# Last layer of a four-layer attention kernel: residual by identity products, weighted values on 64 columns, split output projection

**Profiler page.** How to read it: one execution, slowest core, us unless ns; L and a number is a source line. 1 busy time by engine, 2 the same in 40 slices (tenths; PEclk the granted TensorE clock), 3 DMA queues, 4 the chain that set the end, 5 groups by cost and what they waited for, 6 DMA issues and landing times.

```text
span 403.7 us, 8673 instructions; the slowest of 8 cores (402.2 to 403.7 us)
## 1 busy us (share of the span) xinstructions
PE 395.2 (98%) x3173; PEld 340.4 (84%) x3173; DVE 276.5 (68%) x605; ACT 246.4 (61%) x594; POOL 93.6 (23%) x137
## 2 busy tenths in 40 slices
PE   7999999999999999999999999999999999999996
PEld 7888898988998889898898988978866978767695
DVE  2668788776777677687687754663695675698522
ACT  4566676566577475566666563853685765699510
POOL 0612173431435051361532432000100400100000
PEclk9999999999999999999999999999999999999999
DMA  7899998856543305962743453399850599900000
GB/s 174 249 307 246 228 321 181 282 142 186 167 134 106 105 2 134 319 191 89 208 138 124 124 190 106 85 291 300 296 155 4 143 297 262 304 6 3 0 3 23
DMA packets 15389, 66.86 MB, mean 166 GB/s; under 512 B 1434, under 2 KB 2684, under 8 KB 9076
## 3 DMA queue, kind: packets, MB, share of 16 engines
q1 hardware_dynamic: 15078, 65.94, 55.9%
q10 hardware_dynamic: 270, 0.37, 0.4%
HBM read 66.06 MB, written 0.25 MB: 164 GB/s over the span
## 4 chain that ended last, share of the span: by engine, by line
PE 89%; DVE 6%; ACT 2%; DMA 1%; issue 1%; SPq 0%; ACTq 0%
PE bank_proj L304 13%; PE bank_proj L305 13%; PE bank_proj L306 13%; PE bank_o L821 5%; PE bank_x L304 4%; PE bank_o L313 4%; PE bank_s L313 4%; PE bank_x L306 4%; PE bank_x L305 4%; PE bank_t L808 2%; PE bank_o L975 2%; DVE piece_low L1428 2%; PE bank_s L951 2%; PE bank_proj L934 2%; DVE ps L1645 1%; PE bank_x L986 1%
## 5 line engine op out<-in xcount | busy, mean ns | idle before, releaser
L1428 DVE TENSOR_TENSOR piece_low<-raw,piece_high 128x512 fp32r<-128x512 f32 x123 | 84.6, 721 | 8.1 <-ACT piece_high L1140 6.8
L1140 ACT CAST piece_high<-raw 128x512 fp32r<-128x512 f32 x123 | 71.6, 619 | 7.8 <-DMA raw<-in_block 6.2
L1869 POOL TENSOR_SCALAR p<-p,rinv 112x376 f32<-112x376 f32 x32 | 39.2, 1225 | 146.0 <-DVE rinv L1556 146.0
L304 PE MATMUL bank_proj<-ctxT_high,piece_high 128*128 128x376 f32 (+1 forms) x140 | 47.9, 342 | 1.0 <-DVE piece_low L1428 1.0
L306 PE MATMUL bank_proj<-ctxT_high,piece_low 128*128 128x376 f32 (+1 forms) x140 | 47.3, 338 | 0.0
L305 PE MATMUL bank_proj<-ctxT_low,piece_high 128*128 128x376 f32 (+1 forms) x140 | 47.3, 338 | 0.0
L304 PE MATMUL bank_proj<-vblock_high,ctxT_high 128*128 128x512 f32 x108 | 42.7, 395 | 0.0
L305 PE MATMUL bank_proj<-vblock_low,ctxT_high 128*128 128x512 f32 x108 | 42.3, 392 | 0.0
L306 PE MATMUL bank_proj<-vblock_high,ctxT_low 128*128 128x512 f32 x108 | 42.2, 391 | 0.0
L1428 DVE TENSOR_TENSOR vblock_low<-raw,vblock_high 128x512 fp32r<-128x512 f32 x39 | 31.6, 822 | 11.3 <-ACT vblock_high L1140 11.3
L1180 ACT ACTIVATE kT_high<-bank_proj,cols 128x375 fp32r<-128x375 f32 x32 | 18.4, 574 | 33.0 <-PE bank_proj L306 33.0
(11 more groups left out here) (268 smaller groups left out, 912.2 us busy)
## 6 DMA issues: line engine op xcount, KB each, us to landing
raw<-in_block SPq DMA_DIRECT2D x32, 1024.0 KB, 7.4
raw<-in_qw SPq DMA_DIRECT2D x7, 1024.0 KB, 8.3
raw<-in_m0up SPq DMA_DIRECT2D x4, 1024.0 KB, 5.8
raw<-in_m1up SPq DMA_DIRECT2D x4, 1024.0 KB, 9.9
raw<-in_block SPq DMA_DIRECT2D x8, 256.0 KB, 4.3
row<-in_rows SPq DMA_DIRECT2D x8, 224.0 KB, 11.9
raw<-in_qw SPq DMA_DIRECT2D x4, 256.0 KB, 4.7
raw<-in_l1q SPq DMA_DIRECT2D x1, 1024.0 KB, 12.5
```

What stands on the lines that cost most here:

```text
L304: pe.matmul(out, sh, mh, start=first, stop=False)
L1140: nc.scalar.copy(split_piece(u)[0], raw_piece(u)).then_inc(w_high, 1)
L1428: nc.vector.tensor_tensor(low, raw_piece(u), high, ALU.subtract).then_inc(w_split, 1)
L1869: nc.gpsimd.tensor_scalar(p[:, n % 2, 0:SKB], p[:, n % 2, 0:SKB], rinv[:, n % 2:n % 2 + 1], None, ALU.mult).then_inc(p_normed, 1)
```

**Starting point.**

- time, median of 3 runs: 405.68 us (405.12 to 405.96)
- profiled execution, its own time: 405.51 us
- its span, slowest core: 403.7 us (all cores 402.2 to 403.7)
- granted TensorE clock, all cores: 0.999 to 1.0 of full
- PE, PEld busy: 98%, 84% of the span
- DVE, ACT, POOL busy: 68%, 61%, 23%
- chain that ended last: PE 89%, DVE 6%, ACT 2%, DMA 1%
- cast of 128x512 into a high part (L1140, ACT), mean: 619 ns
- subtraction of 128x512 for a low part (L1428, DVE), mean: 721 ns
- last fortieth of the span, PE busy: 0.6

**Computes.**

```python
# layer 2, end
out = out @ Wo + bo
x = out + hidden_state
mu = mean(x); var = mean((x - mu) ** 2)
x = (x - mu) * rsqrt(var + 1e-6) * gamma + beta
# layer 3, one head of width 512
q = x @ w_q.T
k = ctx @ w_k.T
v = ctx @ w_v.T
probs = softmax(q @ k.T / sqrt(512))
context = probs @ v
return x + alpha * (context @ w_o.T)
```

**Modification.**

- **Residual.** The residual row `xr` is split in a high and a low part by GpSimd, and TensorE adds both to layer 2's output sum in PSUM by two products with an identity matrix, early in layer 2's attention. DVE's add of the residual goes; statistics and normalisation read PSUM.
- **Fills.** Of the 12 products of tile 1 two go into the end of layer 2's attention (`last`), nine ahead of the turning, one between its halves. Of tile 2 two stand ahead of the queries, two ahead of the scores and eight behind them (before: four, one and seven).
- **Table.** The exponential's table is loaded after the features are evicted instead of after the deviation.
- **Weighted values.** Each product of 128 output features is run as two products on 64 columns of the array.
- **Output projection.** `l3o` is split (ScalarE casts, DVE subtracts), the weighted values too, and the projection is run as 24 split products of 256 columns instead of 8 plain ones.

```diff
...
 
 
         v1 = late("v1", [KW, 4, D])
+        exact = late("exact", [SQ, SQ], F32R)
+        rest = ring[C].at(slice(0, SQ), slice(None))
 
         gf, g = qf, qs
 
...
                     else:
                         h, = sides
                         pe.matmul(xbank[0:SQ, side(h)], feature(at), plain(name, at, h * D // 2, D // 2),
-                                  start=(at == 0 and h == 0), stop=False)
+                                  start=False, stop=False)
                     if at == C - 1:
                         mm.then_inc(sum_done, 1)
 
-                def attend(a, keys_of, values_of, name, ahead=lambda: None, behind=lambda: None):
+                def attend(a, keys_of, values_of, name, ahead=lambda: None, behind=lambda: None, last=lambda: None):
                     for k in range(1, a.groups + 4):
                         if k == 1:
                             ahead()
...
                             if by_halves and a.ends(k - 3) is not None:
                                 attention_out(a, a.ends(k - 3), name, (0,))
                             turn_weights(a, HG * (k - 1) + 3)
+                        if k == a.groups + 2:
+                            last()
                         if a.ends(k - 3) is not None and not by_halves:
                             attention_out(a, a.ends(k - 3), name)
 
...
                 scores(SMALL["2"], 0, keys2)
                 latent("2", "Q", 2)
                 latent("2", "Q", 3)
+
+                def rest_summed():
+                    pe.wait_ge(small["2"]["lat_out"], LAT["2"].index(("Q", 2)) + 1)
+                    pe.wait_ge(ident_exact, 1)
+                    pe.wait_ge(rest_split, 1)
+                    for part in range(2):
+                        pe.matmul(xbank[0:SQ, :], exact[:, :], rest[part], start=(part == 0), stop=False)
+
+                def more_values():
+                    values3(0, range(9, VALUE_STEPS))
+                    rest_summed()
+
                 attend(SMALL["2"], keys2, lambda i, t, r: v2[:, i % 2, t, band(r)], "l2o",
-                       lambda: values3(0, range(6, 9)), lambda: values3(0, range(9, VALUE_STEPS)))
-
-
-                values3(1, range(VALUE_STEPS))
+                       lambda: values3(0, range(6, 9)), more_values, lambda: values3(1, range(0, 2)))
+
+
+                values3(1, range(2, 11))
                 pe.wait_ge(ln_half, 1)
                 for i in range(C):
                     if i == 2:
+                        values3(1, range(11, VALUE_STEPS))
                         pe.wait_ge(ln_normed, 5)
                     mm = pe.transpose(turn_bank(i), xn[:, i * P:(i + 1) * P], ident[0:SQ, 0:SQ])
                     if i == 1:
                         mm.then_inc(turned_half, 1)
                 mm.then_inc(turned, 1)
-                values3(2, range(0, 4))
+                values3(2, range(0, 2))
                 halves("l3q", feature, lambda h: pe.wait_ge(turn_dve if h else turn_act, 7), q3_banks, q3_done)
                 halves("l3k", lambda k: qf[:, 0, k * SQ:(k + 1) * SQ], lambda h: pe.wait_ge(q3_out, h + 1), t3_banks,
                        t3_done)
-                values3(2, range(4, 5))
+                values3(2, range(2, 4))
                 for k in range(C):
                     if k % 2 == 0:
                         pe.wait_ge(t3_split, k // 2 + 1)
                     mm = products(pe, s3_bank[0:SQ, 0:SKP], qs.at(slice(None), 0, slice(k * SQ, (k + 1) * SQ)),
                                   c.at(slice(None), k), k == 0, k == C - 1)
                 mm.then_inc(s3_done, 1)
-                values3(2, range(5, VALUE_STEPS))
+                values3(2, range(4, VALUE_STEPS))
                 pe.wait_ge(e3_done, 1)
                 for t in range(KT):
                     pe.transpose(pt3_banks[t][0:KW, 0:SQ], p3[:, t * KW:(t + 1) * KW], ident[0:SQ, 0:SQ]
...
                         pe.wait_ge(pt3_act, t // 2 + 1)
                     pe.wait_ge(v3_out, t + 1)
                     for i in range(C):
-                        mm = pe.matmul(y3_banks[i // 2][:, (i % 2) * SQ:(i % 2 + 1) * SQ],
-                                       v3[:, t, i * P:(i + 1) * P], pt3[0:KW, 0, t, :], start=(t == 0 and i % 2 == 0),
-                                       stop=(t == KT - 1 and i % 2 == 1))
+                        mm = by_columns(pe, y3_banks[i // 2][:, (i % 2) * SQ:(i % 2 + 1) * SQ],
+                                        v3[:, t, i * P:(i + 1) * P], pt3[0:KW, 0, t, :], t == 0 and i % 2 == 0,
+                                        t == KT - 1 and i % 2 == 1)
                         if t == KT - 1 and i % 2:
                             mm.then_inc(y3_done, 1)
-                loaded(pe, "l3o")
+                def out3(i, k, y_part, w_part, first=False, last=False):
+                    return pe.matmul(o3_banks[i][0:SQ, 0:D // 2], (qs.high, qs.low)[y_part][:, 1, k * SQ:(k + 1) * SQ],
+                                     (ring[k].high, ring[k].low)[w_part][:, side(i)], start=first, stop=last)
+
                 for h in range(2):
-                    pe.wait_ge(y3_act if h else y3_dve, 1)
+                    chunks = (2 * h, 2 * h + 1)
+                    pe.wait_ge(y3_high, h + 1)
+                    pe.wait_ge(o3_split, chunks[-1] + 1)
                     for i in range(2):
-                        for k in (2 * h, 2 * h + 1):
-                            mm = pe.matmul(o3_banks[i][0:SQ, 0:D // 2], qf[:, 0, k * SQ:(k + 1) * SQ],
-                                           plain("l3o", k, i * D // 2, D // 2), start=(k == 0), stop=(k == C - 1))
+                        for k in chunks:
+                            out3(i, k, 0, 0, first=(k == 0))
+                            out3(i, k, 0, 1)
+                    pe.wait_ge(y3_split, h + 1)
+                    for i in range(2):
+                        for k in chunks:
+                            mm = out3(i, k, 1, 0, last=(k == C - 1))
                         if h:
                             mm.then_inc(o3_done, 1)
 
...
                 attend(SMALL["2"], NEXT["2"])
                 prepare(ACT.Sqrt)
                 deviation(3, "eps6")
-                prepare(ACT.Exp)
 
 
                 act.wait_ge(turned_half, 1)
...
                     step = nc.scalar.activation(featT[:, i, :], turn_bank(i), ACT.Identity, scale=col("l2_gamma", i),
                                                 bias=col("l2_beta", i))
                 step.then_inc(turn_act, 1)
+                prepare(ACT.Exp)
                 act.wait_ge(v3_done, 2)
                 nc.scalar.copy(v3[:, 1, :], v3_banks[1][0:KW, :]).then_inc(v3_out, 1)
+                loaded(act, "l3o")
+                for k in range(C):
+                    nc.scalar.copy(ring[k].high[:, :], plain("l3o", k, 0, D)).then_inc(o3_high, 1)
                 for h in range(2):
                     act.wait_ge(t3_done, h + 1)
                     nc.scalar.copy(qs.high[:, 0, half3(h)], t3_banks[h][:, 0:2 * SQ]).then_inc(t3_high, 1)
...
                 for t in (0, 2):
                     act.wait_ge(pt3_done, t + 1)
                     nc.scalar.copy(pt3[0:KW, 0, t, :], pt3_banks[t][0:KW, 0:SQ]).then_inc(pt3_act, 1)
-                act.wait_ge(y3_done, 2)
-                nc.scalar.copy(qf[:, 0, half3(1)], y3_banks[1][:, 0:2 * SQ]).then_inc(y3_act, 1)
+                for h in range(2):
+                    act.wait_ge(y3_done, h + 1)
+                    nc.scalar.copy(qs.high[:, 1, half3(h)], y3_banks[h][:, 0:2 * SQ]).then_inc(y3_high, 1)
 
 
             @block.vector
...
 
                 attend(SMALL["2"], mask2[:, :], 1.0, [], first_values)
                 dve.wait_ge(sum_done, 2)
-                add_residual(5, y)
-                mean(4, y)
+                total = xbank[0:SQ, :]
+                mean(4, total)
                 dve.wait_ge(ln_dev, 5)
                 nc.vector.reciprocal(rstd[:, :], dev[:, :]).then_inc(ln_rstd, 1)
                 dve.wait_ge(ln_rstd, 5)
                 for h in range(2):
-                    nc.vector.tensor_scalar(xn[:, side(h)], y[:, side(h)], mv[:, 0:1], rstd[:, :], ALU.subtract, ALU.mult
-                                            ).then_inc(ln_normed if h else ln_half, 1)
+                    nc.vector.tensor_scalar(xn[:, side(h)], total[:, side(h)], mv[:, 0:1], rstd[:, :], ALU.subtract,
+                                            ALU.mult).then_inc(ln_normed if h else ln_half, 1)
                 turn_out(6, *affine_norm)
 
                 dve.wait_ge(ln_half, 1)
...
                 dve.wait_ge(affine, 1)
                 dve.wait_ge(row_loaded[7 % ROWSLOTS], 16 * (7 // ROWSLOTS + 1))
                 nc.vector.tensor_tensor(x[:, :], x[:, :], rowbuf[7 % ROWSLOTS][:, :], ALU.add).then_inc(affine, 1)
+                def output_low(k):
+                    dve.wait_ge(o3_high, k + 1)
+                    nc.vector.tensor_tensor(ring[k].low[:, :], plain("l3o", k, 0, D), ring[k].high[:, :], ALU.subtract
```

(24 more changed lines are left out.)

**Effect.** New time over old: 0.998, so close to no change.

| | before | changed |
|---|---|---|
| median, us | 405.65 (20 runs) | 405.04 (20 runs) |
| ratio | | 0.998, 95% interval 0.9972 to 0.9989 |
| profiled execution's own time, us | 405.51 | 405.24 |
| its span, slowest core, us | 403.7 | 403.4 |

The account below looks back on a forecast made before the run. TensorE was taken to bound the last layer, so its own work and any gap count. From 405.68 us, the front's +0.3 and the tail's -0.75 gave 405.2 us, range 404.4 to 406.0.

Parts of the forecast that it names:

- TensorE bounds the kernel here, and the residual's add brings it nothing by itself: Last layer: waits name almost only PE; removing DVE's 0.7 us add, already hidden by 12 fills, brings PE nothing.
- Two identity products, half hidden in a wait of the attention, +0.2 us: Layer 2's attention: PE gains two products of about 0.23 us each, half hidden in a wait, costing 0.2 us.
- Two fills into the wait for the last feature of the attention (featT), -0.46 us: End of layer 2's attention: two fills move into PE's half-microsecond wait for the last featT, saving 0.46 us.
- A gap of 0.5 to 0.6 us ahead of the key products: After layer 3's query products: PE waits 0.5 to 0.6 us, as ScalarE's and DVE's work delays the queries' eviction.
- Front in all, about 0.3 us lost: Identity products, moved fills and the gap from late query eviction, taken together: about 0.3 us lost.
- Weighted values, -0.27 us: Layer 3's weighted values: 48 half passes take 2.42 us against 2.70 for 24 passes, saving 0.27 us.
- Output projection, -0.7 us, at 0.123 us per split product, and +0.25 because both halves finish together: Last projection: 24 split products save 0.7 us against 3.69; the second closing DVE operation queues, costing 0.25 us.
- The strongest way to slower: Output projection: weight loads hold 256-column split products at 0.17 us, so 24 take 4.15 us; kernel about 406.3 us.

**Why the prediction was right, and which of its steps missed.**

**The main cause.** The kernel became 0.6 us faster (405.65 to 405.04 us) because the stretch from the first weighted-value product to the start of the last closing operation fell from 6.78 to 5.97 us. With the tail's two changes alone, columns of 64 and split output projection, the kernel took 404.71 us against 405.28 of the kernel before in the same session (ratio 0.9984, interval 0.9966 to 1.0002; mean span of all cores 402.11 against 402.80 us), and had the same 5.97. The stretch ahead, from the finished sum of layer 2 to the weighted values, did not become shorter: 15.25 us before, 15.31 after. There the front (residual, fills and table) won 0.35 us when it was run alone, and the casts of the output weights cost 0.41 on top of it. So, change by change, the front is worth -0.35 us, the columns of 64 -0.34, and the split projection only -0.06: -0.47 in its own place, +0.41 ahead, and 0.12 us at the closing stores, which come on top, take that back.

Point by point, as the prediction went:

- *TensorE bounds the kernel here, and the residual's add brings it nothing by itself.* The chain of waits of the kernel before bears this out: it names TensorE without a gap from the sum to the softmax. No run took the add out and left the twelve fills. In the changed kernel, with nine fills behind the sum instead of twelve, the add is no longer hidden: put back alone it made the stretch from the sum to the last closing operation 0.61 us longer (21.28 to 21.89). With the fills and the table moved but the add left to DVE the stretch is 21.89, against 21.21 with the tail's changes alone: 0.43 of these 0.68 us is the late start of the key products, and the other 0.25 shows that moving the fills pays only with the add gone.
- *Two identity products, half hidden in a wait of the attention, +0.2 us.* They cost nothing. From the start of DVE's last sum of layer 1 to the finished sum of layer 2 the kernel before took 36.77 us (342.17 to 378.94), the changed one 36.76 (342.43 to 379.19), with two identity products and two fills more in between; with the residual given back to DVE and the fills left in their new places it was 36.76 too (mean of eight cores). This was the mis-sized term: the products took 0.47 us of TensorE (351.63 to 352.10) where in the kernel before its weight load had stood idle for 0.45 us, waiting for ScalarE's exponentials, and where the chain of waits names DVE (350.15 to 355.87) and not TensorE.
- *Two fills into the wait for the last feature of the attention (featT), -0.46 us of work behind the sum.* The same two numbers show that the two fills cost nothing in their new place. Of the 0.46 us only 0.35 arrived: without the casts the stretch from the sum to the weighted values is 14.90 us against 15.25. The query products start 0.83 us sooner with four fills, 0.92 us of work, fewer ahead of them; what takes the rest was not tried.
- *A gap of 0.5 to 0.6 us ahead of the key products*, from ScalarE's table load, value copy and first cast and DVE's subtraction. The mechanism was right; the key products started 0.43 us later than TensorE needed. With the first subtraction moved behind the queries' eviction, and nothing else, the gap was gone (14.90 us from the sum to the weighted values), and so it was with the table loaded early instead (14.98).
- *Front in all, about 0.3 us lost.* Measured 0.06 us lost: the identity products cost 0 instead of 0.2, the fills brought 0.35 instead of 0.46, and the casts cost 0.41 instead of 0.5 to 0.6.
- *Weighted values, -0.27 us.* With the columns as the only difference between two kernels, from the first weighted-value product to the last closing operation it was 6.78 against 6.44 us: -0.34, the start of the first group among it.
- *Output projection, -0.7 us, at 0.123 us per split product, and +0.25 because both halves finish together.* Four split products took 0.47 us, or 0.118 each, and the projection from its first record to the end of its last 3.07 us (397.09 to 400.16) instead of 3.69. The last closing operation started 0.31 us after that end instead of 0.03. So -0.62 and +0.28. The projection also started 0.13 us sooner after the values, as ScalarE's cast stands ahead of it instead of DVE's copy; the forecast did not have this. With the columns' -0.34 these make the -0.81.
- *The strongest way to slower*, that a split product of 256 columns is held by its weight load at 0.17 us, did not come about: the products followed each other at 0.118 us.
- Not foreseen: the last closing operation, now 0.40 us behind the first, started 2.89 us before the end of the span instead of 2.77. It goes with the split projection: with the plain one, closing operations 0.77 us apart, the distance is 2.75 to 2.77 us in three kernels, and with the split one, 0.40 apart, 2.88 to 2.95 in five (means of eight cores). What in the two stores takes the time was not tried.

So -0.81 + 0.06 + 0.12 = -0.63 us by the trace from the finished sum to the end, -0.61 by the medians, and -0.45 forecast (+0.3 for the front, -0.75 for the tail). The step that missed is the front's +0.3: it charged 0.2 for identity products that cost nothing, as the attention's wait hid them whole and not by half. The gap ahead of the key products, the columns and the split projection did what was forecast, within 0.15 us each. That the total still came out within 0.2 us is in part luck: the 0.12 us at the stores, which the sum did not have, made up for part of it.

On the table load, the Trainium skill (ScalarE: Activation LUTs, "What ACT_TABLE_LOAD costs") gives 1283 ns for the load and another 1380 ns for a drain with every switch. The trace agrees with the first, 1.28 us, and not with the second: the load began 0.02 us after the activation before it and the next activation 0.02 us after its end. By an estimate from that page's figure, a drain of 1.38 us on top would have made the gap ahead of the key products near 1.8 us; it was 0.43, and the measurement decides.

**What to carry to other kernels.**

Two changes that each pay can meet on an engine neither of them is about: alone, the front (residual, fills, table) was worth 0.35 us and the tail (weighted values, output projection) 0.82 us of the stretch from the finished sum to the last closing operation, but together 0.75, because the tail's preparation (cast and subtraction) and the front's late table load stood one behind the other ahead of DVE's eviction of the queries. When work is put onto an idle engine, walk through its order up to the next operation that TensorE waits for; here the move of one 0.69 us subtraction brought the 0.41 us that were missing, and with them the whole 1.16 us (22.03 to 20.87). A change can also pay in its own place and bring nothing in all: the split projection won 0.47 us there, and its casts and the stores took it back. And where an engine off the critical path is made faster while fills cover it, the fills should be taken away as well; that nothing is won otherwise is read from the chain of waits and was not run.

**What the runs showed of the hardware.**

- The cost of reading PSUM in a normalisation: DVE's first half, 256 f32 columns with two per-row scalars, took 0.55 us from PSUM in the chain of waits and 0.42 us from SBUF, and both halves together 0.99 us from PSUM and, in the kernel before, 0.74 us from SBUF. The Trainium skill (VectorE: DVE Perf Modes, "Why PSUM operands drop a tier") has the rule that an fp32 operation with a PSUM operand stays at single rate. The trace agrees in that the operation on PSUM is the slower, by 0.25 us for the two halves. The statistics took 0.70 us from either.
- Split products of 256 columns followed each other at 0.118 us, of 384 at 0.17 and of 512 at 0.23, so 0.45 to 0.46 ns a column at a granted clock of 0.999 to 1.0 of full. Weight loads of 112 columns, 0.17 us each in the trace, did not hold them up: their records start 0.12 us apart and overlap one another.
- Medians of the slowest of eight cores, over 10 to 12 runs, did not rank kernels whose traces differ by 0.3 us: the kernel with the front's changes alone, 0.35 us shorter inside each core, came out at 405.36 us against 405.28. The mean span of all cores over all runs came within 0.15 us of the trace's difference, counted from the finished sum of layer 2 to the end, for all six kernels of the experiments.
